# One attention kernel: 128 of 1,024 low-part columns on VectorE (was 256), and the residual step in one VectorE operation read from PSUM

## The chip, the cores and the metric

The kernel runs on one core of a Trainium2 chip. Its time is the device time of one execution in microseconds. The engines of the core are TensorE (PE; its weight loads are PEld), VectorE (DVE), ScalarE (ACT), GpSimd (POOL) and SyncE (SP), which issues the DMAs here. L12 is line 12 of the kernel.

## What is computed

Two layers over an image x of 2 x 256 x 64 x 64. The change touches the first one alone, a non-local attention with a residual:

```python
def conv1x1(x, w, b):
    return jnp.einsum('oc,bchw->bohw', w, x) + b[None, :, None, None]
theta = conv1x1(inp, w_theta, b_theta)
phi = conv1x1(inp, w_phi, b_phi)
g = conv1x1(inp, w_g, b_g)
L = CH * H                                  # 128 * 64 = 8192
th = theta.reshape(B, L, W)                 # W = 64
ph = jnp.swapaxes(phi.reshape(B, L, W), 1, 2)
gg = g.reshape(B, L, W)
attn = jax.nn.softmax(jnp.matmul(th, ph), axis=-1)
o = jnp.matmul(attn, gg).reshape(B, CH, H, W)
return conv1x1(o, w_out, b_out) + inp
```

The second layer (window attention, a 9 x 9 depthwise convolution, a projection and an MLP) is left as it was.

## The kernel before

The first layer is `nonlocal_part`. Per batch it first projects x (8 chunks), and then runs over 16 **groups** of 512 query rows; a group is 32 **units** of 256 keys. The state of a group stays in PSUM (`acc`). All engines run programs of their own and meet at semaphores; each executes its instructions in the order written.

One unit `u` of group `g` is, engine by engine:

- TensorE: `pair` multiplies 128 query rows with two stretches of 512 keys into `s_max` (L191). These scores serve only to find the row maxima of the **next** group, five units ahead (`LEAD`). Then `weigh(u)`: eight pairs of matmuls of the probabilities with the values, the high part (L214) and the low part `p_low` (L216). Then `score` for unit `u + 3`: four matmuls into `sT` (L200, L201).
- ScalarE: two exponentials of `sT` into `probs` for unit `u + 2` (L347). The upper halves of the fp32 words are the high part `p_high`.
- VectorE: `reduce_pair` takes the maximum of `s_max` (L511, `chunk_max`). There is one `s_max`, so the next `pair` waits for it (`pair_free`). Then `low_probs` computes `probs - p_high` for the first 256 of the unit's 1,024 columns (L517).
- GpSimd: `low_probs` does the same for the other 768 columns (L445), once both exponentials are there.

`SPLIT` is the border between the two shares. `weigh` waits for VectorE's share (`low_ready_d`) before its first 128 columns and for GpSimd's (`low_ready_p`) at column `SPLIT`. `probs` and `p_low` have four buffers, so the low parts are ready about two units ahead.

The end of a group is spread over the units of the next. ScalarE copies `acc` to `accs`; VectorE inverts the denominators at unit 1 (L535, `rden`); GpSimd adds the two parts of the sum at unit 1 (`sum_parts`, L455, `o_sum`) and multiplies with the inverse at unit 6 (`normalise`, L464, `o_grp`). At unit 9 TensorE multiplies with the output weights into the PSUM bank `misc` (`project_out`, L232). At unit 10 ScalarE adds the bias and copies `misc` to `yb` in two halves (`copy_out`, L376). At units 12 and 18 GpSimd adds one half each of `x_res` (`add_residual`, L472), giving `y`. SyncE loads `x_res` for a group once the `y` before is complete, and stores `y` (L174).

At unit 27 VectorE negates the maxima for the next group (`negate`, L529), and at unit 28 TensorE turns them into a row in `misc` (`shift_rows`), after a wait that `misc` has been read (`out_copied`). ScalarE writes them beside the queries (`write_shift`), and the scores of the next group contain the shift. The last group of a batch has no next one: its units have no `pair` and no reduction.

Of the kernel before, what the change touches and what calls it, by code (L numbers as in the profile page):

```python
# [7 lines left out]
ALU = mybir.AluOpType  # L8
ACT = mybir.ActivationFunctionType
X = mybir.AxisListType.X  # L10

P = 128  # L12
B, C, H, W = 2, 256, 64, 64
PIX = H * W
CH = C // 2
KT = C // P
# [30 lines left out]
VEC = {}  # L47
# [8 lines left out]
PAIRS_G = QT * KCH // 2  # L56
LEAD = 5
AHEAD = 3
SPLIT = 2 * P
STAGE_A = 3 * P  # L60
SCORE_BANK = [j % 3 for j in range(TILES - 1)] + [1]

# [6 lines left out]
def nonlocal_part(nc, x, wqk, bqk, wg, wout, vec, ident, x1):  # L69

    with ExitStack() as ctx:
        def sb(name, shape, dt=F32):
            return ctx.enter_context(nc.sbuf_tensor(name, shape, dt))

        def sem(name):
            return ctx.enter_context(nc.semaphore(name))
# [23 lines left out]
        o_sum = sb("o_sum", [P, QT * W])  # L100
        o_grp = sb("o_grp", [P, QT * W])
        x_res = sb("x_res", [P, KT, QT * W])
        yb = sb("yb", [P, KT, QT * W])
        y = sb("y", [P, KT, QT * W])

        sT = ctx.enter_context(nc.psum_tensor("sT", [P, 3, 512], F32))
# [34 lines left out]
        summed = sem("summed")  # L141
        normed = sem("normed")
        out_projected = sem("out_projected")
        out_copied = sem("out_copied")
        res_landed = sem("res_landed")
        y_ready = sem("y_ready")
        y_stored = sem("y_stored")
# [4 lines left out]
        @block.sync  # L152
        def _(sp):
            def load(b, i):

                for k in range(2):
                    sp.wait_ge(g_projected, b * CHUNKS + 2 * i + k + 1)
                    for kt in range(KT):
                        for copy in range(2):
                            sp.dma_start(x_ring[:, k, kt, :, copy], x[b, kt * P:(kt + 1) * P, bass.ts(  # L160
                                2 * i + k, CHUNK)].rearrange("p (r w) -> p r w", w=W)).then_inc(x_landed[k], 16)
            load(0, 0)
            for b in range(B):
                with sp.Fori(1, CHUNKS // 2) as i:
                    load(b, i)
                if b + 1 < B:
                    load(b + 1, 0)
                with sp.Fori(0, GROUPS) as g:

                    sp.wait_ge(y_ready, (b * GROUPS + g) * KT + 2)  # L170
                    sp.dma_start(x_res[:], x[b].rearrange("(k p) n -> p k n", p=P)[
                        :, :, bass.ts(g, QT * W)]).then_inc(res_landed, 16)
                    sp.wait_ge(y_ready, (b * GROUPS + g) * KT + 4)
                    sp.dma_start(x1[b].rearrange("(k p) n -> p k n", p=P)[:, :, bass.ts(g, QT * W)],  # L174
                                 y[:]).then_inc(y_stored, 16)
            sp.wait_ge(y_stored, 16 * (B * GROUPS + 1))

        @block.tensor
        def _(pe):
# [56 lines left out]
            def group(b, g, first, following):  # L236

                for u in range(UNITS):
                    p = u + LEAD
                    if p < PAIRS_G and following >= 1:  # L240
                        pair(b, g + 1, p)
                    elif p >= PAIRS_G and following >= 2:
                        pair(b, g + 2, p - PAIRS_G)
                    if u == 9 and not first:
                        project_out(b, g - 1)
                    if u == 0:
                        pe.wait_ge(acc_copied, b * GROUPS + g + 1)
                    weigh(b, g, u)
                    if u == 28 and following >= 1:
                        pe.wait_ge(out_copied, b * GROUPS + g + 1)  # L250
                        shift_rows(b, g + 1)
                    n = u + AHEAD
                    if n == UNITS and following >= 1:
                        pe.wait_ge(shift_ready, b * GROUPS + g + 2)
                    for k in range(2):
                        if n < UNITS:
                            score(b, g, 2 * n + k)
                        elif following >= 1:
                            score(b, g + 1, 2 * (n - UNITS) + k)
# [4 lines left out]
            with pe.Fori(0, B) as b:  # L264
# [47 lines left out]
                pe.wait_ge(ones_ready, 3)  # L312
                pe.wait_ge(g_ready, (b + 1) * CHUNKS + 1)

                pe.wait_ge(out_copied, b * GROUPS + 1)
                shift_rows(b, 0)
                pair(b, 1, 0)
                pe.wait_ge(shift_ready, b * GROUPS + 1)
# [14 lines left out]
        def _(act):  # L333
# [34 lines left out]
                act.wait_ge(rden_done, b * GROUPS + g + 1)  # L368
                nc.scalar.activation(accs[:], acc[:, :, 0:2 * VX], ACT.Identity).then_inc(acc_copied, 1)

            def copy_out(b, g):

                act.wait_ge(out_projected, b * GROUPS + g + 2)
                act.wait_ge(y_ready, (b * GROUPS + g) * KT + 2)
                for ct in range(KT):
                    last = nc.scalar.activation(yb[:, ct], misc[:, ct * QT * W:(ct + 1) * QT * W], ACT.Identity,  # L376
                                                bias=vec_sb[:, VEC["b_out"] + ct:VEC["b_out"] + ct + 1])
                last.then_inc(out_copied, 1)

            def group(b, g, first, following):  # L380
                for u in range(UNITS):
                    n = u + 2
                    for k in range(2):
                        if n < UNITS:
                            exponent(b, g, 2 * n + k)
                        elif following >= 1:
                            exponent(b, g + 1, 2 * (n - UNITS) + k)
                    if u == 10 and not first:
                        copy_out(b, g - 1)
                    if u == 20 and following >= 2:  # L390
                        stage(b, g + 2, slice(0, STAGE_A), PAIRS_G - 8, qm_staged_a)
                    if u == 28 and following >= 1:
                        write_shift(b, g + 1)
                    if u == 29 and following >= 2:
                        stage(b, g + 2, slice(STAGE_A, GROUP), PAIRS_G, qm_staged_b)
                copy_acc(b, g)

            with act.Fori(0, B) as b:
# [23 lines left out]
                    group(b, g, False, 2)  # L422
                group(b, GROUPS - 2, False, 1)
                group(b, GROUPS - 1, False, 0)
                copy_out(b, GROUPS - 1)

        @block.gpsimd
        def _(pool):

            for s, n in ((qk_biased, 1), (split_done, 1), (g_ready, 1), (normed, 1), (rden_done, 1), (summed, 1),  # L430
                         (out_projected, 1), (out_copied, 1), (acc_copied, 1), (first_free, 2), (pair_free, 1),
                         (pv_done, 4), (y_ready, 2), (y_stored, 16)):
                pool.sem_inc(s, n)


# [28 lines left out]
                nc.gpsimd.tensor_tensor(o_grp[:].rearrange("p (t w) -> p t w", w=W),  # L464
                                        o_sum[:].rearrange("p (t w) -> p t w", w=W), scale, ALU.mult).then_inc(normed, 1)

            def add_residual(b, g, ct):
                if ct == 0:
                    pool.wait_ge(out_copied, b * GROUPS + g + 2)
                    pool.wait_ge(res_landed, 16 * (b * GROUPS + g + 1))  # L470
                    pool.wait_ge(y_stored, 16 * (b * GROUPS + g) + 16)
                nc.gpsimd.tensor_tensor(y[:, ct], yb[:, ct], x_res[:, ct], ALU.add).then_inc(y_ready, 1)  # L472

            def group(b, g, first, following):
                for u in range(UNITS):
                    n = u + 2
                    if n < UNITS:
                        low_probs(b, g, n)
                    elif following >= 1:
                        low_probs(b, g + 1, n - UNITS)  # L480
                    if not first:
                        if u == 1:
                            sum_parts(b, g - 1)
                        if u == 6:
                            normalise(b, g - 1)
                        if u == 12:
                            add_residual(b, g - 1, 0)
                        if u == 18:
                            add_residual(b, g - 1, 1)

            with pool.Fori(0, B) as b:
                low_probs(b, 0, 0)
                low_probs(b, 0, 1)
                group(b, 0, True, 2)
                with pool.Fori(1, GROUPS - 2) as g:
                    group(b, g, False, 2)
                group(b, GROUPS - 2, False, 1)
                group(b, GROUPS - 1, False, 0)
                sum_parts(b, GROUPS - 1)
                normalise(b, GROUPS - 1)  # L500
                add_residual(b, GROUPS - 1, 0)
                add_residual(b, GROUPS - 1, 1)

        @block.vector
        def _(dve):
# [19 lines left out]
            def negate(b, g):  # L525
# [3 lines left out]
                nc.vector.tensor_reduce(neg_max[:], chunk_max[:].rearrange("p (t k) -> p t k", t=QT), X, ALU.max,  # L529
                                        negate=True).then_inc(neg_ready, 1)  # L530

            def invert(b, g):
                dve.wait_ge(acc_copied, b * GROUPS + g + 2)
                dve.wait_ge(normed, b * GROUPS + g + 1)
                nc.vector.reciprocal(rden[:].rearrange("p (b t) -> p b t", b=2).unsqueeze(3),  # L535
                                     accs[:].rearrange("p b (t w) -> p b t w", t=2)[:, :, :, W:W + 1]).then_inc(rden_done, 1)

            def group(b, g, first, following):
                for u in range(UNITS):
# [11 lines left out]
                        low_probs(b, g + 1, n - UNITS)  # L551
                    if u == 1 and not first:
                        invert(b, g - 1)

            first_flat = first_cm[:].rearrange("p k t -> p (k t)")
            dve.wait_ge(weights_landed, 16 * LOADS)
            nc.vector.tensor_copy(ident_bf[:], ident_sb[:]).then_inc(ident_ready, 1)
            with dve.Fori(0, B) as b:
# [59 lines left out]
                group(b, GROUPS - 2, False, 1)  # L618
                group(b, GROUPS - 1, False, 0)
                invert(b, GROUPS - 1)  # L620


def load_band(engine, taps, band, band_landed, n, s):
# [944 lines left out]
```

## Time and profile before

| | us |
|---|---|
| median of 3 runs | 3922.34 (3921.58 to 3924.42) |
| the profiled execution | 3924.8 |
| its span | 3923.0 |
| TensorE busy in the span | 3585.6 (91%) |
| VectorE busy | 2725.3 (69%) |
| ScalarE busy | 1822.8 (46%) |
| GpSimd busy | 1752.9 (45%) |

The attention layer takes up the first 2378 us or so of the span, and nearly all of GpSimd's work lies there. The busy shares are averages over stages with different limits. Inside the attention TensorE and VectorE are both busy for about 98% of the time (from 600 to 1000 us: 394.0 and 393.1 of 400), so the share doesn't tell which of them sets the pace. The time of a busy instruction includes time in which it stands still inside the engine.

### The profile page before, as it was taken

Reading aid. Unit: us, or ns where it says so; the run is one execution under the profiler, and the core shown is the slowest. Engines: PE = TensorE matmul, PEld = TensorE weight load, DVE = VectorE, ACT = ScalarE, POOL = GpSimd, SP = SyncE. Lnnn points to the kernel's source line nnn. Section 1 sums busy time; section 2 is a strip of 40 time slices with the busy share of each in tenths; the row PEclk is TensorE's granted clock in tenths of the full one; section 3 lists DMA queues with packets and bytes.
Section 4 is the critical chain, followed back from the end, with each engine's and each line's share of the span. In section 5 each row is a group of like instructions: output and inputs, shape, how many; then the busy total and the mean of one; then the engine's idle time right before and its main releaser. Section 6 shows DMA issues by size and latency. Waiting matters only on the chain. (4 is left out here: it accounts for less than half of the span.)

```text
span 3923.0 us, 86514 instructions
## 1 busy us (share of the span) xinstructions
PE 3585.6 (91%) x31060; PEld 2102.5 (54%) x31424; DVE 2725.3 (69%) x3079; ACT 1822.8 (46%) x3182; POOL 1752.9 (45%) x1295
## 2 busy tenths in 40 slices
PE   6899999999997899999999996888885698999999
PEld 4455555555565455555555564555555696434334
DVE  6899999999986899999999984556550005222221
ACT  3455555555564455555555563444442220323222
POOL 1377777777781277777777782222220000000000
PEclk9899999999999999999999997888887898999999
DMA  3100000000002000000000004111118992000000
GB/s 83 36 7 7 9 5 11 5 11 5 11 13 55 16 7 5 11 5 11 5 11 5 11 7 106 43 49 40 47 38 186 206 202 87 22 32 32 22 32 16
DMA packets 313513, 148.36 MB, mean 38 GB/s; under 512 B 272320, under 2 KB 291392, under 8 KB 312384
## 3 DMA queue, kind: packets, MB, share of 16 engines
q1 hardware_dynamic: 306656, 121.05, 13.2%
q10 hardware_dynamic: 6752, 25.91, 2.6%
q8 instruction: 67, 1.10, 0.1%
q14 instruction: 38, 0.31, 0.0%
HBM read 113.36 MB, written 33.55 MB: 37 GB/s over the span
## 5 line engine op out<-in xcount | busy, mean ns | idle before, releaser
L445 POOL TENSOR_TENSOR p_low<-probs 128x768 bf16<-128x768 f32 x1024 | 1509.0, 1476 | 748.4 <-ACT probs L347 748.2
L347 ACT ACTIVATE probs<-sT 128x512 f32<-128x512 f32 x2048 | 1112.4, 595 | 837.4 <-PE sT L201 836.0
L511 DVE TENSOR_REDUCE chunk_max<-s_max 128x1 f32<-128x1024 f32 x960 | 1164.3, 1213 | 43.9 <-PE s_max L191 39.6
L517 DVE TENSOR_TENSOR p_low<-probs 128x256 bf16<-128x256 f32 x1024 | 981.3, 958 | 32.7 <-ACT probs L347 30.8
L214 PE MATMUL acc<-g_sb,probs 128*128 128x129 bf16 x8192 | 866.8, 222 | 5.8 <-POOL p_low L445 5.8
L214 PEld LDWEIGHTS acc<-g_sb,probs 128*128 128x128 bf16 x8192 | 717.4, 97 | 225.9 <-issue 203.3
L216 PE MATMUL acc<-g_sb,p_low 128*128 128x65 bf16 x8192 | 828.8, 193 | 0.0
L201 PE MATMUL sT<-q,kl 128*128 (+1 forms) x2048 | 778.1, 380 | 19.0 <-issue 0.4
L216 PEld LDWEIGHTS acc<-g_sb,p_low 128*128 128x128 bf16 x8192 | 730.9, 98 | 11.3
L200 PE MATMUL sT<-q,kh 128*128 (+1 forms) x1698 | 645.9, 380 | 0.3
L191 PE MATMUL s_max<-kh,qm_staged 64*128 64x512 bf16 x1920 | 375.9, 388 | 17.0 <-DVE chunk_max L511 6.7
L191 PEld LDWEIGHTS s_max<-kh,qm_staged 64*128 64x128 bf16 x1920 | 92.1, 93 | 435.7 <-DVE chunk_max L511 409.5
L1169 PE MATMUL conv<-conv_v_ch,band 128*64 128x128 f32 x2560 | 200.1, 282 | 77.0 <-DMA band<-in_taps 42.3
L200 PEld LDWEIGHTS sT<-q,kh 128*128 128x128 bf16 x2048 | 199.9, 98 | 125.7 <-issue 2.5
L201 PEld LDWEIGHTS sT<-q,kl 128*128 128x128 bf16 x2048 | 200.8, 98 | 121.6 <-issue 1.4
L788 POOL TENSOR_TENSOR window_att<-window_att,window_amax 128x512 f32<-128x512 f32 x64 | 66.7, 1042 | 423.1 <-DVE window_amax L1035 421.8
L1169 PEld LDWEIGHTS conv<-conv_v_ch,band 128*64 128x64 f32 x2560 | 196.4, 138 | 80.8 <-issue 80.5
L1369 PE MATMUL mlp_ob<-mlp_hid,fc2w_sb 128*128 128x512 f32 x512 | 235.4, 592 | 0.0
L1179 DVE COPY gz<-conv 128x512 f32 x32 | 22.1, 691 | 259.7 <-PE conv L1169 259.7
L1369 PEld LDWEIGHTS mlp_ob<-mlp_hid,fc2w_sb 128*128 128x128 f32 x512 | 97.3, 190 | 122.5 <-issue 118.9
L1149 ACT ACTIVATE conv_v_ch<-conv_v_sb 128x576 f32 x64 | 73.6, 1199 | 191.2 <-PE conv L1169 161.7
L820 PE MATMUL window_pj<-window_xn,window_qkvw_sb 128*128 128x512 f32 x128 | 103.7, 986 | 53.7 <-ACT window_xn L922 53.7
(106 smaller groups left out, 3361.7 us busy)
## 6 DMA issues: line engine op xcount, KB each, us to landing
band<-in_taps SPq DMA_DIRECT2D x128, 320.0 KB, 6.0
x_ring<-in_x SPq DMA_DIRECT2D x64, 256.0 KB, 3.7
conv_v_sb<-v_scratch ACTq DMA_DIRECT2D x16, 1024.0 KB, 18.7
x_res<-in_x SPq DMA_DIRECT2D x32, 256.0 KB, 2.7
x_scratch<-y SPq DMA_DIRECT2D x32, 256.0 KB, 2.2
window_x_in<-x_scratch SPq DMA_DIRECT2D x16, 512.0 KB, 3.5
v_scratch<-window_vt SPq DMA_DIRECT2D x512, 16.0 KB
o_scratch<-window_o_sb ACTq DMA_DIRECT2D x16, 512.0 KB, 2.9
```

The costliest lines, as they stand in the source:

```text
L191: last = nc.tensor.matmul(s_max[:, half], qm[rows, t * P:(t + 1) * P], kh[rows, (c + half) * 512:(c + half + 1) * 512], start=True, stop=True)
L200: nc.tensor.matmul(sT[:, SCORE_BANK[j]], kh[:, ks], q1[:, qs], start=True, stop=False)
L201: nc.tensor.matmul(sT[:, SCORE_BANK[j]], kl[:, ks], q2[:, qs], start=False, stop=True).then_inc(scored, 1)
L214: nc.tensor.matmul(out, p_high[:, u % 4, cols], g_sb[:, 2 * u + k, :], start=u == 0 and k == 0 and t % 2 == 0, stop=False, skip_group_chec ...
L216: last = nc.tensor.matmul(out[:, 0:W + 1], p_low[:, u % 4, cols], g_sb[:, 2 * u + k, 0:W + 1], start=False, stop=False, skip_group_check=True)
L347: nc.scalar.activation(probs[:, u % 4, k * GROUP:(k + 1) * GROUP], sT[:, SCORE_BANK[j]], ACT.Exp).then_inc(exped, 1)
L445: nc.gpsimd.tensor_tensor(p_low[:, u % 4, SPLIT:], probs[:, u % 4, SPLIT:], p_high[:, u % 4, SPLIT:], ALU.subtract).then_inc(low_ready_p, 1)
L511: nc.vector.tensor_reduce(chunk_max[:, p:p + 1], s_max[:].rearrange("p h n -> p (h n)"), X, ALU.max).then_inc(pair_free, 1)
L517: nc.vector.tensor_tensor(p_low[:, u % 4, 0:SPLIT], probs[:, u % 4, 0:SPLIT], p_high[:, u % 4, 0:SPLIT], ALU.subtract).then_inc(low_ready_ ...
L820: last = nc.tensor.matmul(bank[:], qkvw_sb[:, kt, col:col + P], xn[:, kt], start=kt == 0, stop=kt == KT - 1)
L1169: last = nc.tensor.matmul(conv[s % 2][64 * kt:64 * kt + 64, c], band[:, s, kt, c, e], v_ch[:, s % 2, kt, c, :, 2 * e:2 * e + W], start=e = ...
L1369: last = nc.tensor.matmul(ob[ct][:], fc2w_sb[:, ft, ct * P:(ct + 1) * P], hid[:, ft], start=ft == 0, stop=ft == FT - 1)
```

## The change

`SPLIT` goes from 256 to 128: VectorE computes the low part of 128 columns of each unit and GpSimd that of 896. The wait for GpSimd's share in `weigh` moves with it, from the third to the second 128 columns.

The residual step leaves ScalarE and GpSimd. VectorE does it at unit 10 with two instructions that read `misc` in PSUM, add the bias (a scalar per partition in SBUF) and `x_res`, and write `y`. The buffer `yb` and the semaphore `out_copied` go; `y_ready` now counts one for a group, and what waited for `out_copied` waits for it.

```diff
-SPLIT = 2 * P
+SPLIT = P
...
-                    sp.wait_ge(y_ready, (b * GROUPS + g) * KT + 2)
+                    sp.wait_ge(y_ready, b * GROUPS + g + 1)
...
-                    sp.wait_ge(y_ready, (b * GROUPS + g) * KT + 4)
+                    sp.wait_ge(y_ready, b * GROUPS + g + 2)
...
                     if u == 28 and following >= 1:
-                        pe.wait_ge(out_copied, b * GROUPS + g + 1)
+                        pe.wait_ge(y_ready, b * GROUPS + g + 1)
                         shift_rows(b, g + 1)
...
-                    if u == 10 and not first:
-                        copy_out(b, g - 1)
...
-                        if u == 12:
-                            add_residual(b, g - 1, 0)
-                        if u == 18:
-                            add_residual(b, g - 1, 1)
...
+            def residual(b, g):
+                dve.wait_ge(out_projected, b * GROUPS + g + 2)
+                dve.wait_ge(res_landed, 16 * (b * GROUPS + g + 1))
+                dve.wait_ge(y_stored, 16 * (b * GROUPS + g) + 16)
+                for ct in range(KT):
+                    last = nc.vector.scalar_tensor_tensor(
+                        y[:, ct], misc[:, ct * QT * W:(ct + 1) * QT * W],
+                        vec_sb[:, VEC["b_out"] + ct:VEC["b_out"] + ct + 1], x_res[:, ct], ALU.add, ALU.add)
+                last.then_inc(y_ready, 1)
...
                     if u == 1 and not first:
                         invert(b, g - 1)
+                    if u == 10 and not first:
+                        residual(b, g - 1)
```

The order on VectorE around unit 10 of a group inside the loop over groups. In the rows, ISA and REGISTER_ALU are the waits. Before (a reduction and a low part by turns):

```order
L510 REGISTER_ALU
L511 TENSOR_REDUCE chunk_max<-s_max 128x1
L516 ISA
L517 TENSOR_TENSOR p_low<-probs 128x256
L510 REGISTER_ALU
L511 TENSOR_REDUCE chunk_max<-s_max 128x1
L516 ISA
L517 TENSOR_TENSOR p_low<-probs 128x256
```

And with the change:

```order
L483 REGISTER_ALU
L484 TENSOR_REDUCE chunk_max<-s_max 128x1
L489 ISA
L490 TENSOR_TENSOR p_low<-probs 128x128
L507 REGISTER_ALU
L508 ISA
L510 SCALAR_TENSOR_TENSOR y<-misc,vec_sb,x_res 128x256 x2
L483 REGISTER_ALU
L484 TENSOR_REDUCE chunk_max<-s_max 128x1
L489 ISA
L490 TENSOR_TENSOR p_low<-probs 128x128
```

The two residual instructions stand behind the low part of unit 12 and ahead of the reduction of pair 16.

GpSimd around unit 12 before:

```order
L444 ISA
L445 TENSOR_TENSOR p_low<-probs 128x768
L470 REGISTER_ALU
L471 ISA
L472 TENSOR_TENSOR y<-yb,x_res 128x256
L444 ISA
L445 TENSOR_TENSOR p_low<-probs 128x768
```

And with the change, from the multiplication of unit 6 on:

```order
L431 TENSOR_TENSOR p_low<-probs 128x896
L450 TENSOR_TENSOR o_grp<-o_sum,rden 128x256
L430 ISA
L431 TENSOR_TENSOR p_low<-probs 128x896
L430 ISA
L431 TENSOR_TENSOR p_low<-probs 128x896
```

Behind it GpSimd has only low parts until the next group.

## Rows read from the trace of the kernel before

**Rows 1.** The page, groups: line, engine, operation, count | busy us, mean ns | idle before.
```profile
L517 DVE TENSOR_TENSOR p_low<-probs 128x256 bf16<-128x256 f32 x1024 | 981.3, 958 | 32.7 <-ACT probs L347 30.8
```

**Rows 2.** Waits, 400 to 1000 us: us in total, times, longest.
```profile
PEld s_max L191 <- DVE chunk_max L511: 123.3, 274, 0.6
```

**Rows 3.** Timeline of one undisturbed unit: start, us, engine [idle before].
```profile
633.98 0.38 PE L201 MATMUL sT<-q,kl 128*128 x1
...
634.29 0.39 PE L191 MATMUL s_max<-kh,qm_staged 64*128 64x512 bf16 x2
634.72 1.22 DVE L511 TENSOR_REDUCE chunk_max<-s_max 128x1 f32<-128x1024 f32 x1 [0.76 <-PE s_max L191]
635.01 0.84 ACT L376 ACTIVATE yb<-misc,vec_sb 128x256 f32<-128x256 f32 x2
635.20 1.47 POOL L445 TENSOR_TENSOR p_low<-probs 128x768 bf16<-128x768 f32 x1 [1.52 <-ACT probs L347]
...
635.86 1.09 DVE L517 TENSOR_TENSOR p_low<-probs 128x256 bf16<-128x256 f32 x1
...
636.28 0.39 PE L191 MATMUL s_max<-kh,qm_staged 64*128 64x512 bf16 x2
636.87 1.21 DVE L511 TENSOR_REDUCE chunk_max<-s_max 128x1 f32<-128x1024 f32 x1
```

**Rows 4.** Timeline around GpSimd's first residual addition (unit 12).
```profile
640.61 0.91 POOL L472 TENSOR_TENSOR y<-yb,x_res 128x256 f32<-128x256 f32 x1
...
641.48 1.47 POOL L445 TENSOR_TENSOR p_low<-probs 128x768 bf16<-128x768 f32 x1
...
641.99 1.23 DVE L517 TENSOR_TENSOR p_low<-probs 128x256 bf16<-128x256 f32 x1
...
642.26 0.39 PE L191 MATMUL s_max<-kh,qm_staged 64*128 64x512 bf16 x2
...
643.15 1.21 DVE L511 TENSOR_REDUCE chunk_max<-s_max 128x1 f32<-128x1024 f32 x1
...
644.42 0.39 PE L191 MATMUL s_max<-kh,qm_staged 64*128 64x512 bf16 x2
```

**Rows 5.** Timeline: pairs around the negated maximum, then behind the shift.
```profile
602.78 0.39 PE L191 MATMUL s_max<-kh,qm_staged 64*128 64x512 bf16 x2
...
604.99 0.39 PE L191 MATMUL s_max<-kh,qm_staged 64*128 64x512 bf16 x2
...
609.20 0.39 PE L191 MATMUL s_max<-kh,qm_staged 64*128 64x512 bf16 x2
...
611.28 0.39 PE L191 MATMUL s_max<-kh,qm_staged 64*128 64x512 bf16 x2
```

**Rows 6.** Timeline around GpSimd's o_sum and the pairs behind it.
```profile
617.61 0.82 POOL L455 TENSOR_TENSOR o_sum<-accs 128x256 f32<-128x256 f32 x1
...
619.25 0.39 PE L191 MATMUL s_max<-kh,qm_staged 64*128 64x512 bf16 x2
...
621.33 0.39 PE L191 MATMUL s_max<-kh,qm_staged 64*128 64x512 bf16 x2
```

**Rows 7.** Durations by line: ns min/median/max, first and last start.
```profile
L445 POOL TENSOR_TENSOR p_low<-probs x1024: 1460/1466/1647, 145.4 to 2368.7; 128x768 bf16<-128x768 f32 x171
L472 POOL TENSOR_TENSOR y<-yb,x_res x64: 722/909/910, 246.3 to 2377.2; 128x256 f32<-128x256 f32 x64
```

**Rows 8.** Later stages: VectorE reading PSUM, beside GpSimd; two instructions; one's duration.
```profile
2700.02 1.04 POOL L788 TENSOR_TENSOR window_att<-window_att,window_amax 128x512 f32<-128x512 f32 x1 [1.49 <-DVE window_amax L1035]
...
2700.69 0.65 DVE L1031 TENSOR_TENSOR window_att<-window_sc,window_rpb_sb 128x512 f32<-128x512 f32 x1
...
3508.59 1.41 DVE L1479 SCALAR_TENSOR_TENSOR mlp_y<-mlp_ob,vec_sb,mlp_x 128x512 f32<-128x512 f32 x2 [6.43 <-PE mlp_ob L1369]
L1479 DVE SCALAR_TENSOR_TENSOR mlp_y<-mlp_ob,vec_sb,mlp_x x32: 740/746/752, 3355.6 to 3919.1; 128x512 f32<-128x512 f32 x32
```

**Rows 9.** Timeline: last group of the first batch; end of the stage.
```profile
1170.78 17.54 POOL L445 TENSOR_TENSOR p_low<-probs 128x768 bf16<-128x768 f32 x11
...
2376.54 1.40 POOL L472 TENSOR_TENSOR y<-yb,x_res 128x256 f32<-128x256 f32 x2 [3.33 <-ACT yb L376]
```

More of the change, by code:

```diff
@@ L102, in nonlocal_part @@
         x_res = sb("x_res", [P, KT, QT * W])
-        yb = sb("yb", [P, KT, QT * W])
         y = sb("y", [P, KT, QT * W])
@@ L143, in nonlocal_part @@
         out_projected = sem("out_projected")
-        out_copied = sem("out_copied")
         res_landed = sem("res_landed")
@@ L313, in _ @@
                 pe.wait_ge(g_ready, (b + 1) * CHUNKS + 1)
-                pe.wait_ge(out_copied, b * GROUPS + 1)
+                pe.wait_ge(y_ready, b * GROUPS + 1)
                 shift_rows(b, 0)
@@ L369, in copy_acc @@
                 nc.scalar.activation(accs[:], acc[:, :, 0:2 * VX], ACT.Identity).then_inc(acc_copied, 1)
[L371 to L378, printed above, removed]
             def group(b, g, first, following):
@@ L424, in _ @@
                 group(b, GROUPS - 1, False, 0)
-                copy_out(b, GROUPS - 1)
         @block.gpsimd
@@ L430, in _ @@
             for s, n in ((qk_biased, 1), (split_done, 1), (g_ready, 1), (normed, 1), (rden_done, 1), (summed, 1),
-                         (out_projected, 1), (out_copied, 1), (acc_copied, 1), (first_free, 2), (pair_free, 1),
-                         (pv_done, 4), (y_ready, 2), (y_stored, 16)):
+                         (out_projected, 1), (acc_copied, 1), (first_free, 2), (pair_free, 1),
+                         (pv_done, 4), (y_ready, 1), (y_stored, 16)):
                 pool.sem_inc(s, n)
@@ L465, in normalise @@
                                         o_sum[:].rearrange("p (t w) -> p t w", w=W), scale, ALU.mult).then_inc(normed, 1)
[L467 to L472, printed above, removed]
             def group(b, g, first, following):
@@ L500, in _ @@
                 normalise(b, GROUPS - 1)
-                add_residual(b, GROUPS - 1, 0)
-                add_residual(b, GROUPS - 1, 1)
         @block.vector
@@ L620, in _ @@
                 invert(b, GROUPS - 1)
+                residual(b, GROUPS - 1)
 def load_band(engine, taps, band, band_landed, n, s):
```

## Prediction

> **What bounds the kernel now.** I read the page's list of groups first, then the waits inside the attention stage, then the timeline of single units, because a change of 0.1 us per unit can only be seen there. The stage has 1,024 units (2 batches x 16 groups x 32). In each, GpSimd and VectorE share the low parts: GpSimd's piece has 768 columns and takes 1.466 us in the median [rows 7], VectorE's has 256 and takes 0.958 us on average [rows 1]. That second number is the one to stop at: 256 columns should not cost nearly as much as 768.
>
> The waits say that TensorE's load of the pair of maximum scores waited 123.3 us, 274 times, for VectorE's reduction [rows 2]. Taken at its word VectorE would be the bound. The timeline corrects it. At 634.29 the pair starts 0.31 us behind the last score matmul (633.98), although VectorE had been idle for 0.76 us, waiting for this very pair [rows 3]. So 0.31 us is TensorE's own step, and the 1.99 us from one pair to the next (634.29 to 636.28) is TensorE's own period. **TensorE bounds the undisturbed unit**; VectorE follows closely.
>
> How closely: in an undisturbed unit the pair starts at 0; GpSimd's piece starts at 0.91 (635.20) and ends at 2.38; VectorE's piece starts at 1.57 and ends at 2.66; the next reduction starts at 2.58 (636.87), takes 1.21 and ends at 3.79; the next pair but one is due at 3.98 [rows 3]. Where the pair really waits for a reduction, it starts 0.06 behind its end (reduction to 644.36, pair at 644.42) [rows 4]. The slack is thus 3.98 - 3.79 - 0.06 = 0.13 to 0.14 us.
>
> The second reading: VectorE's piece always ends 0.27 us behind the end of GpSimd's. 635.20 + 1.47 + 0.28 = 636.95 for a duration of 1.09; 641.48 + 1.47 + 0.27 = 643.22 for one of 1.23 [rows 3, 4]. It was not slowed; it **stood still until GpSimd's instruction was over** and then took the time of its 256 columns. What times VectorE is GpSimd's end, not VectorE's own columns.
>
> Where the slack is used up, TensorE is late. The sign is a distance of pairs over 1.99. Per group: 0.22 at the negated maximum (602.78 to 604.99) [rows 5], 0.09 behind the shift (609.20 to 611.28) [rows 5], 0.09 behind o_sum [rows 6], somewhat less behind o_grp, and 0.17 behind each of the two residual additions (642.26 to 644.42) [rows 4]. Together about 0.8 us a group.
>
> **The change part by part.** *Split.* GpSimd gets 128 columns more. No 896-column piece is in the trace. The lower bound is the slope between its 256-column addition, 0.722 us where nothing disturbs it [rows 7], and the 768 columns: (1.466 - 0.722) / 512 = 1.45 ns a column, 0.18 us. The upper bound is in proportion: 1.466 / 6 = 0.24 us. I take 0.20, nearer the slope, since an instruction has a fixed part. VectorE's stretch behind GpSimd's end falls by half of 0.27, 0.13 us. Net, VectorE's piece ends 0.07 **later** in each unit, though it is half as large. The slack covers that: 0.14 - 0.07 leaves 0.07, so an undisturbed unit costs nothing. If the cover went, each further 0.01 us would cost some 9 us.
>
> By the Trainium skill (GPSIMD Engine Reference, Elementwise — side-by-side cycle accounting) a two-input GpSimd operation of 2,048 fp32 columns takes 4,497 ns; that would be an estimated 0.28 us for 128 columns. The undisturbed unit would just lose its slack, and the time would be an estimated 3963 us. Our rows, at most 1.9 ns a column with everything in it, speak for less.
>
> *Places already late* pay the delay in full. Negated maximum and shift: +0.07 each. At o_sum and o_grp two GpSimd pieces lie in a row with a small operation between them: 2 x 0.20. Against it, the small operation now starts to work 0.13 earlier (it is itself held up by VectorE's stretch: the addition takes 0.909 in the middle, 0.722 at least [rows 7]), and VectorE's last stretch is 0.13 shorter: 0.40 - 0.27 = +0.13 each.
>
> *Residual off GpSimd.* Both additions go, and with them the two late pairs: -0.34 us. ScalarE's two copies go as well (635.01 to 635.85 [rows 3]); they ended before the score matmuls that lead to its next exponential, due some 2 us behind those of 633.98, and give nothing inside a group.
>
> *Residual onto VectorE*, in unit 10 between its piece for unit 12 and the reduction of pair 16. The nearest row is a pair of the same operation with 512 columns: 1.41 us for two, one taking 0.746 [rows 8], so a step of 0.664. With 256 columns fewer (0.27 at the rate above) that is a step of 0.40 and a duration of 0.48. The reduction of pair 16 starts two steps later, 0.80 us. It is queued behind the residual on VectorE, and pair 17 on TensorE waits for it. The waits that the residual brings (the projection, x_res landed, y stored) are over long before: the projection is a unit older, the loads a group. In numbers: GpSimd's piece 635.20 + 1.67 = 636.87, VectorE's to 637.00, the residual from 636.92 to 637.80, the reduction 637.72 to 638.93, the pair 638.99 instead of 638.27: **+0.72 us**. Nothing covers it: TensorE's long project_out step lies ahead of reduction 15, and VectorE spends that time idle (the 0.76 us).
>
> *Sum of a group:* 0.07 + 0.07 + 0.13 + 0.13 - 0.34 + 0.72 = +0.78. Groups with both pairs and a residual: 14 a batch, 28; 28 x 0.78 = **+21.8 us**.
>
> *Last group of a batch.* It has no pairs and TensorE is faster, so GpSimd works without a break, 17.54 us for 11 pieces, 1.595 each [rows 9]: 1.42 of its own and 0.17 behind VectorE. New: +0.20 - 0.12 = +0.08, times 32 = 2.6; less two additions (2 x 0.87) and 2 x 0.13: +0.6, twice: +1.1 us. *End of the stage:* 0.84 on ScalarE [rows 3], a handover and 1.40 on GpSimd [rows 9] become 0.88 on VectorE: -1.6 us.
>
> Total: 21.8 + 1.1 - 1.6 = +21.3 us. The profiled execution took 3924.8 us and would take 3946; it lies 2.5 us above the median of the runs, so from the median: 3922.3 + 21.3 = **3943.6 us**. With 0.18 and 0.24 us for the new columns, and 0.66 to 1.0 us for the residual, the same sum gives 3936 to 3955.
>
> **The rivals.** (a) *Faster:* VectorE and GpSimd share their way to SBUF at a reduced rate and VectorE's half-sized piece takes half the time, some 0.47. It then ends 0.5 us before the next pair can be reduced; all late pairs of today vanish (-0.78 a group), and the residual fits almost whole into the gap and the slack (+0.03). 28 x -0.75 = -21: 3901 us. It wins if VectorE's piece is no longer tied to GpSimd's end. Against it stands the constant 0.27 to 0.28 behind that end for durations of 1.09 and 1.23 [rows 3, 4]. The Trainium skill (SBUF — State Buffer, Who interferes with whom) has the pair of ports as an exclusive lock, held for a whole instruction; by that rule, too, this rival would fall.
>
> (b) *Places cancel:* the residual's delay is mostly absorbed, because the piece ahead of it gets to SBUF before GpSimd or because its two instructions overlap more. At +0.3 instead of 0.72 a group gets +0.36, and with the lower price of the columns about +0.15: 3926 to 3932, around 3928. For it: the price of the residual is scaled, not seen.
>
> (c) *The residual is held up too:* it reads x_res and the bias from SBUF. If its second instruction has to stand until GpSimd's next piece is over (near 638.9), reduction 16 ends at 640.36 and the pair comes 2.1 us late: 0.06 + 2.1 = 2.15 a group, 60 us: 3982 us. Against it: an addition with one input in PSUM took 0.65 us for 512 columns while GpSimd was busy from 2700.02 to 2701.06 [rows 8]; it did not stand still.
>
> (d) *The 0.27 is a fixed cost,* not the time of the columns. Then all 0.20 go against a slack of 0.14: 0.06 in every undisturbed unit (1.6 a group), and 0.13 more at each late place, 0.27 at the double ones: about 3.3 a group, 93 us: 4015 us.
>
> **How the numbers follow.** Forecast 0.54; (a) 0.14; (b) 0.16; (c) 0.10; (d) 0.06. A measurement of this kernel tells about 0.2%, 7.8 us, from no change: 3914.5 to 3930.2 us. Faster: (a) and 0.02 of (b), 0.16. Same: 0.10 of (b). Slower: 0.54 + 0.04 + 0.10 + 0.06 = 0.74. The range leaves out (a) and (d), 0.20, and runs from 3918 to 3985; the forecast's own is 3936 to 3955.
>
> **What the new profile would show.** GpSimd's piece near 1.67; VectorE's 128 columns ending 0.13 behind it, with a mean of some 0.9, hardly less than now; an undisturbed period still 1.99; pair 17 about 0.7 late in every group; no lateness at units 12 and 18. A VectorE mean near 0.5 would say (a); a residual instruction of over 1 us (c); a period over 2.0 in plain units (d), or a GpSimd piece of over 1.74.

## The result and the profile after

| | us |
|---|---|
| before | 3922.61 (3921.58 to 3924.42, 4 executions) |
| changed | 3950.13 (3945.63 to 3953.86, 4 executions) |
| ratio, 95% interval | 1.0069 (1.0052 to 1.0087) |
| profiled execution, its span | 3945.63, 3943.8 |

The changed kernel is slower by 27.5 us; 3943.6 was forecast. The profiled execution was the fastest of the four, and its span is 20.8 us above that of before. Timed again over five executions (the last experiment below), the changed kernel lies 25.5 us above the kernel before.

From the page of the changed kernel, the groups of the two low parts (in answer to [rows 1]; columns: line, engine, operation, count, busy us, mean ns, idle before):

```profile
L431 POOL TENSOR_TENSOR p_low<-probs 128x896 bf16<-128x896 f32 x1024 | 1721.2, 1683 | 622.3 <-ACT probs L345 617.9
...
L490 DVE TENSOR_TENSOR p_low<-probs 128x128 bf16<-128x128 f32 x1024 | 960.9, 938 | 30.6 <-ACT probs L345 30.6
```

VectorE has half as many columns as before and the instruction takes 0.938 us on average instead of 0.958. In the median it is 0.935 instead of 0.936 (ns min/median/max, before and changed):

```profile
L517 DVE TENSOR_TENSOR p_low<-probs x1024: 409/936/1608, 148.8 to 2367.5; 128x256 bf16<-128x256 f32 x171
```

```profile
L490 DVE TENSOR_TENSOR p_low<-probs x1024: 274/935/1505, 147.9 to 2391.8; 128x128 bf16<-128x128 f32 x171
```

GpSimd's takes 1.683 instead of 1.476. The waits from 400 to 1000 us have hardly moved ([rows 2] had 123.3 us, 274 times, 0.6 at most):

```profile
PEld s_max L189 <- DVE chunk_max L484: 129.7, 271, 1.2
```

Only the longest one has doubled. Beside it TensorE now has 9.5 us, 27 times, in which the matmuls of the pair wait for the same reduction; before there was no such group. The rest is in the timeline of the changed kernel (start, us, engine, line, operation, names; idle before): an undisturbed unit first, then the pairs around the negated maximum, the pairs behind o_sum, and the place of the residual.

```profile
602.39 0.39 PE L189 MATMUL s_max<-kh,qm_staged 64*128 64x512 bf16 x2
...
603.30 1.68 POOL L431 TENSOR_TENSOR p_low<-probs 128x896 bf16<-128x896 f32 x1 [0.32 <-ACT probs L345]
...
604.19 0.94 DVE L490 TENSOR_TENSOR p_low<-probs 128x128 bf16<-128x128 f32 x1
...
604.38 0.39 PE L189 MATMUL s_max<-kh,qm_staged 64*128 64x512 bf16 x2
...
605.05 1.21 DVE L484 TENSOR_REDUCE chunk_max<-s_max 128x1 f32<-128x1024 f32 x1
...
606.37 0.39 PE L189 MATMUL s_max<-kh,qm_staged 64*128 64x512 bf16 x2
...
608.66 0.39 PE L189 MATMUL s_max<-kh,qm_staged 64*128 64x512 bf16 x2 [0.23 <-DVE chunk_max L484]
...
623.01 0.39 PE L189 MATMUL s_max<-kh,qm_staged 64*128 64x512 bf16 x2
...
625.24 0.39 PE L189 MATMUL s_max<-kh,qm_staged 64*128 64x512 bf16 x2 [0.16 <-DVE chunk_max L484]
...
638.35 0.39 PE L189 MATMUL s_max<-kh,qm_staged 64*128 64x512 bf16 x2
...
639.27 1.68 POOL L431 TENSOR_TENSOR p_low<-probs 128x896 bf16<-128x896 f32 x1 [1.47 <-ACT probs L345]
...
639.93 1.17 DVE L490 TENSOR_TENSOR p_low<-probs 128x128 bf16<-128x128 f32 x1
...
640.34 0.39 PE L189 MATMUL s_max<-kh,qm_staged 64*128 64x512 bf16 x2
...
641.02 0.86 DVE L510 SCALAR_TENSOR_TENSOR y<-misc,vec_sb,x_res 128x256 f32<-128x256 f32 x2
641.81 1.21 DVE L484 TENSOR_REDUCE chunk_max<-s_max 128x1 f32<-128x1024 f32 x1
...
643.07 0.39 PE L189 MATMUL s_max<-kh,qm_staged 64*128 64x512 bf16 x2 [0.66 <-DVE chunk_max L484]
```

What to see, against [rows 3 to 6]:

- The undisturbed unit, one in which no pair is late, still takes 1.99 us (602.39 to 604.38). VectorE's low part stands until GpSimd's ends (603.30 + 1.68 = 604.98) and ends 0.15 later, at 605.13. The next reduction starts 0.67 behind its pair's start (605.05 against 604.38), where it was 0.59 before. The slack has shrunk, not gone.
- Negated maximum: 2.29 us from pair to pair (606.37 to 608.66), before 2.21. Behind o_sum: 2.23 (623.01 to 625.24), before 2.08.
- Residual: the low part ends at 641.10, two residual instructions follow, the reduction starts at 641.81 and ends at 643.02. The pair starts at 643.07, 2.73 behind the one before: 0.74 late.

Three durations (ns min/median/max), the first two the sizes that the prediction had to scale, in answer to [rows 7, 8]:

```profile
L431 POOL TENSOR_TENSOR p_low<-probs x1024: 1674/1681/1732, 145.4 to 2393.1; 128x896 bf16<-128x896 f32 x171
...
L510 DVE SCALAR_TENSOR_TENSOR y<-misc,vec_sb,x_res x64: 466/470/485, 241.5 to 2400.6; 128x256 f32<-128x256 f32 x64
...
L441 POOL TENSOR_TENSOR o_sum<-accs x32: 637/692/693, 222.0 to 2396.4; 128x256 f32<-128x256 f32 x32
```

Where the time went can be counted over the whole stage. I took the distances between the starts of all pairs from the timeline and added up what each has above 1.993 us (those between 2.03 and 2.9 us; about 6 us of each sum, 28 x 0.22, is the shift's own work on TensorE). This **lateness** is used for the experiments too.

| kernel | lateness, us | start of the last pair |
|---|---|---|
| before | 29.4 | 2308.56 |
| changed | 52.3 | 2331.67 |

The lateness grew by 22.9 us and the last pair starts 23.1 us later. Two distances in the sum of before, 1.2 us of it, are not VectorE's: from 145 to 170 us, the first units of the stage, TensorE's granted clock, which is either 2.4 or 1.2 GHz, was on average 0.81 of the higher level before and 0.93 here. Without them the lateness grew by 24.1 us. The length of a whole group shows the change without that stretch. The pair behind the output projection starts at 634.29 and again at 700.01 before, and at 638.35 and 704.95 here. All 26 groups that can be measured in this way take 65.71 to 65.72 us before and 66.58 to 66.60 here: **+0.88 us a group**, and 28 x 0.88 = 24.6 us.

Behind the last pair, the last group is 1.5 us longer (up to the last o_sum, 63.26 to 64.76) and the end of the stage 1.5 us shorter. The stages after the attention took 2.3 us less in this execution than in that of before, with the same instructions; among all profiled executions here they vary between 1542.8 and 1551.1 us. A few microseconds of any single difference are that.

### The profile page after: what moved, and what is told of

Read it like the earlier page. It is cut to its first block and busy times, and to the rows that moved or that the text cites. A ratio compares the mean times of both kernels' runs of the same rounds, so it can differ in the third digit from the quotient of the medians.

```text
span 3943.8 us, 86387 instructions
## 1 busy us (share of the span) xinstructions
PE 3586.7 (91%) x31060; PEld 2102.9 (53%) x31424; DVE 2734.1 (69%) x3143; ACT 1800.4 (46%) x3118; POOL 1904.6 (48%) x1231
## 5 line engine op out<-in xcount | busy, mean ns | idle before, releaser
L431 POOL TENSOR_TENSOR p_low<-probs 128x896 bf16<-128x896 f32 x1024 | 1721.2, 1683 | 622.3 <-ACT probs L345 617.9
L490 DVE TENSOR_TENSOR p_low<-probs 128x128 bf16<-128x128 f32 x1024 | 960.9, 938 | 30.6 <-ACT probs L345 30.6
```

The costliest lines, as they stand in the source:

```text
L431: nc.gpsimd.tensor_tensor(p_low[:, u % 4, SPLIT:], probs[:, u % 4, SPLIT:], p_high[:, u % 4, SPLIT:], ALU.subtract).then_inc(low_ready_p, 1)
L490: nc.vector.tensor_tensor(p_low[:, u % 4, 0:SPLIT], probs[:, u % 4, 0:SPLIT], p_high[:, u % 4, 0:SPLIT], ALU.subtract).then_inc(low_ready_ ...
```

## Experiments

Times are medians. The kernel before, run beside them, had 3923.73 us beside the first four, 3923.96 beside the next four and 3924.77 beside the last.

| kernel | us | ratio to before, 95% interval | lateness, us |
|---|---|---|---|
| e1: split 128/896 alone | 3952.86 | 1.0071 (1.0055 to 1.0088) | 51.0 |
| e2: residual on VectorE alone | 3926.73 | 1.0011 (1.0002 to 1.0021) | 37.0 |
| e3: changed, residual one step earlier | 3929.25 | 1.0013 (1.0003 to 1.0022) | 32.4 |
| e4: changed, VectorE's low part with one SBUF input | 3899.75 | 0.9932 (0.9916 to 0.9949) | 8.3 |
| e5: split 512/512, residual early on VectorE | 3895.20 | 0.9923 (0.9909 to 0.9936) | 8.3 |
| e6: split 384/640, residual early on VectorE | 3896.53 | 0.9925 (0.9910 to 0.9940) | 10.7 |
| e7: before, split 512/512 alone | 3897.63 | 0.9930 (0.9915 to 0.9945) | 8.8 |
| e8: changed, split 512/512 | 3906.91 | 0.9953 (0.9938 to 0.9968) | 23.6 |
| e9: changed, again | 3950.23 | 1.0067 (1.0054 to 1.0081) | 53.6 |

### The two parts one by one

e1, on the kernel before:

```diff
-SPLIT = 2 * P
+SPLIT = P
```

> The kernel before with the split at 128/896 alone; the residual stays on ScalarE and GpSimd. Theory (VectorE's low part stands still until GpSimd's instruction is over, so GpSimd's 0.21 us more per piece delays it, and its own 128 columns less give back 0.13): undisturbed units stay at 1.99 us; a group loses 0.08 at the negated maximum, 0.08 behind the shift, and 0.13 to 0.17 behind each of the four small GpSimd operations (o_sum, o_grp, two residual additions), together 0.7 to 0.85 us; 28 groups 20 to 24 us, the two last groups of a batch some 4 us more: 3945 to 3951 us. Rival (rate shared, only the residual on VectorE makes the changed kernel slower): the smaller VectorE piece removes late pairs, 3900 to 3920 us.

It took 3952.86 us, 29.1 above the kernel before and 2 above the upper end of what the theory gave. The rival, by which the smaller VectorE piece takes late pairs away, is out by over 30 us. Timeline of e1 around the first residual addition on GpSimd (VectorE's rows, then GpSimd's, are from the same stretch):

```profile
646.06 0.78 POOL L472 TENSOR_TENSOR y<-yb,x_res 128x256 f32<-128x256 f32 x1
646.80 3.37 POOL L445 TENSOR_TENSOR p_low<-probs 128x896 bf16<-128x896 f32 x2
...
647.31 1.32 DVE L517 TENSOR_TENSOR p_low<-probs 128x128 bf16<-128x128 f32 x1
648.55 1.21 DVE L511 TENSOR_REDUCE chunk_max<-s_max 128x1 f32<-128x1024 f32 x1
...
649.82 0.39 PE L191 MATMUL s_max<-kh,qm_staged 64*128 64x512 bf16 x2 [0.27 <-DVE chunk_max L511]
```

The piece behind the addition runs to 648.48, VectorE's to 648.63, the reduction to 649.76; the pair follows at 649.82, 2.32 us behind the one before. That is 0.33 late, where [rows 4] had 0.17; it is 0.33 behind the second addition too. Behind o_sum and o_grp the growth is the same 0.16.

e2, on the changed kernel:

```diff
-SPLIT = P
+SPLIT = 2 * P
```

> The changed kernel with the split back at 256/768: only the residual step is moved to VectorE. Theory: the two late pairs behind GpSimd's additions go (-0.34 us a group), pair 17 is 0.80 - 0.14 = 0.66 us late; +0.32 us a group, 9 us; the last groups and the end of the stage give back about 5 us: 3924 to 3929 us. Rival (the residual's place costs nothing and the larger GpSimd piece is the whole loss): 28 x -0.34 and the 5 us, 3905 to 3910 us.

3926.73 us, 3.0 above before, inside the theory's 3924 to 3929. In the timeline of e2 the residual and the reduction behind it:

```profile
636.89 0.86 DVE L510 SCALAR_TENSOR_TENSOR y<-misc,vec_sb,x_res 128x256 f32<-128x256 f32 x2
637.67 1.21 DVE L484 TENSOR_REDUCE chunk_max<-s_max 128x1 f32<-128x1024 f32 x1
...
638.94 0.39 PE L189 MATMUL s_max<-kh,qm_staged 64*128 64x512 bf16 x2 [0.58 <-DVE chunk_max L484]
```

The reduction would have started at 636.89 and starts 0.78 later; the pair is 2.65 behind the one before, 0.66 late. The two parts do not add up: 29.1 + 3.0 = 32.1, both together 25 to 28. With the wider GpSimd piece, each addition on GpSimd costs 0.33 instead of 0.17, so taking the two away is worth 0.66 a group, nearly what the residual costs on VectorE (0.74).

### The place of the residual

e3, on the changed kernel; unit 10 has the residual at its head:

```diff
                 for u in range(UNITS):
+                    if u == 10 and not first:
+                        residual(b, g - 1)
                     p = u + LEAD
...
                     if u == 1 and not first:
                         invert(b, g - 1)
-                    if u == 10 and not first:
-                        residual(b, g - 1)
```

> The changed kernel with the residual on VectorE one step earlier, at the head of unit 10, ahead of the reduction of pair 15 instead of behind the low part of unit 12. VectorE idles there for 0.84 us while TensorE runs the output projection. Theory: the residual fills that idle time, the reduction of pair 15 starts at most 0.15 us later, which the slack of the next pair takes; the 0.74 us late pair of every group goes, 28 x 0.74 = 21 us: 3926 to 3931 us against 3950 of the changed kernel. Rival (the residual is held up by its waits or by GpSimd, wherever it stands): no gain, 3945 to 3953 us.

3929.25 us, 21 less than the changed kernel, and 19.9 us of lateness less. VectorE's timeline in e3:

```profile
634.30 0.86 DVE L510 SCALAR_TENSOR_TENSOR y<-misc,vec_sb,x_res 128x256 f32<-128x256 f32 x2
635.23 1.23 DVE L484 TENSOR_REDUCE chunk_max<-s_max 128x1 f32<-128x1024 f32 x1
636.37 1.17 DVE L490 TENSOR_TENSOR p_low<-probs 128x128 bf16<-128x128 f32 x1
637.46 1.21 DVE L484 TENSOR_REDUCE chunk_max<-s_max 128x1 f32<-128x1024 f32 x1
```

The same two instructions of 0.86 us now end at 635.16, before the reduction can start anyway (635.23). It is no more late than without them. The work is the same; two instructions earlier, ahead of a reduction and a low part, it costs nothing. So the residual's waits are no part of its price. GpSimd was idle while the two ran here (from 634.23 to 635.71); that it doesn't hold them up is read from the changed kernel, where 60 of the 64 overlap with its next piece and none takes over 0.485 us.

### Why VectorE's low part takes 0.94 us

e4, on the changed kernel:

```diff
-                nc.vector.tensor_tensor(p_low[:, u % 4, 0:SPLIT], probs[:, u % 4, 0:SPLIT], p_high[:, u % 4, 0:SPLIT],
-                                        ALU.subtract).then_inc(low_ready_d, 1)
+                nc.vector.tensor_reduce(p_low[:, u % 4, 0:SPLIT], probs[:, u % 4, 0:SPLIT].unsqueeze(2), X,
+                                        ALU.max).then_inc(low_ready_d, 1)
```

> The changed kernel, but VectorE's low part of 128 columns is a reduction over an axis of length one of probs alone: one SBUF input instead of two, same 128 columns, same bf16 output. It leaves out the subtraction of the high part for these columns. Theory (the wait for GpSimd comes with the second SBUF input): the instruction takes about 0.27 us instead of 0.94, ends before GpSimd's does, the late pairs at the negated maximum, behind the shift, o_sum and o_grp go nearly all (0.29 + 0.17 + 0.23 + 0.21 = 0.9 us a group less about 0.1) and the residual's pair is late by 0.80 - 0.30 - some 0.4 of idle time = 0.1 instead of 0.74: 28 x 1.4 = 40 us, near 3910 us. Rival (VectorE is slowed by something else, such as waiting for the exponentials): the instruction stays at 0.94 us and the time at 3950.

The duration (ns min/median/max) of VectorE's instruction in e4, then its timeline:

```profile
L490 DVE TENSOR_REDUCE p_low<-probs x1024: 272/276/289, 148.7 to 2345.7; 128x128 bf16<-128x128 f32 x171
```

```profile
593.22 1.68 POOL L431 TENSOR_TENSOR p_low<-probs 128x896 bf16<-128x896 f32 x1 [0.31 <-ACT probs L345]
...
593.88 0.28 DVE L490 TENSOR_REDUCE p_low<-probs 128x128 bf16<-128x128 f32 x1
594.30 0.39 PE L189 MATMUL s_max<-kh,qm_staged 64*128 64x512 bf16 x2
594.73 1.23 DVE L484 TENSOR_REDUCE chunk_max<-s_max 128x1 f32<-128x1024 f32 x1 [0.58 <-PE s_max L189]
...
596.29 0.39 PE L189 MATMUL s_max<-kh,qm_staged 64*128 64x512 bf16 x2
```

It runs from 593.88 to 594.16, in the middle of GpSimd's instruction (593.22 to 594.90), and none of 1,024 took over 0.289 us. Same columns, same moment, same GpSimd piece; what is gone is the second SBUF input. The operation is another one too, a maximum instead of a subtraction. That this makes the difference is unlikely by [rows 8]: a TENSOR_TENSOR on VectorE with one of its inputs in PSUM was not held up beside GpSimd either (0.65 us for 512 columns). VectorE then has 0.58 us to spare in an undisturbed unit, which is still 1.99 us long (594.30 to 596.29), and nearly all lateness goes (8.3 us left, 6 of it the shift).

The time fell to 3899.75 us, 10 below the 3910 expected. A group takes 64.94 us, 1.65 less than in the changed kernel where I expected 1.4: neither the pair behind the residual nor that behind the negated maximum is late at all. That is 28 x 0.25 = 7 us, and the last groups of the two batches, which I had left out, are 1.6 us shorter each. By the Trainium skill (SBUF — State Buffer, Who interferes with whom) VectorE with two SBUF inputs contends with a GpSimd instruction that reads SBUF; with at most one, and outside its modes with two ports, it does not. These rows agree: 0.94 against 0.28 us.

### The border in the other direction

e5, on the changed kernel, with the edit of e3 and

```diff
-SPLIT = P
+SPLIT = 4 * P
```

> Split 512/512, the residual on VectorE at the head of unit 10. Theory (GpSimd's end times VectorE): GpSimd's piece takes 1.47 - 2 x 0.215 = 1.04 us and ends 1.95 behind the pair, VectorE's 512 columns end 0.53 behind that, at 2.48, so the reduction can start with its pair's scores at 2.43, earlier than today's 2.58. Undisturbed units stay at 1.99; all late pairs go (52 us of lateness in the changed kernel, of which 6 belong to the shift itself), and the last groups of the batches are no longer bound by GpSimd: 3893 to 3902 us. Rival (VectorE's own columns count, and 512 of them make it the bound): an undisturbed unit of over 2.0 us, 3950 us or more.

e6 is the same with `SPLIT = 3 * P`.

> Split 384/640, the residual on VectorE at the head of unit 10. Theory: GpSimd's piece 1.25 us, ends at 2.16; VectorE's 384 columns end 0.40 behind, at 2.56; slack 0.24 instead of 0.14. The late pairs at o_sum, o_grp and behind the shift go, the negated maximum keeps about 0.1: 3898 to 3908 us. Rival (VectorE's columns count): slower than the kernel before, 3930 us or more.

Both are faster than either kernel: 3895.20 and 3896.53 us (expected 3893 to 3902 and 3898 to 3908, the second missed by 1.5). Of the gain some 20 and 18 us come from the pairs. From the last pair of a batch to the end of GpSimd's last piece it is 58.3 and 58.5 us instead of 61.8, twice 3.5 and 3.3 us; the expectation for 384 columns had not counted that. From the timeline of e5:

```profile
609.17 1.04 POOL L431 TENSOR_TENSOR p_low<-probs 128x512 bf16<-128x512 f32 x1 [0.96 <-ACT probs L345]
...
609.83 0.93 DVE L490 TENSOR_TENSOR p_low<-probs 128x512 bf16<-128x512 f32 x1
...
610.25 0.39 PE L189 MATMUL s_max<-kh,qm_staged 64*128 64x512 bf16 x2
610.68 1.23 DVE L484 TENSOR_REDUCE chunk_max<-s_max 128x1 f32<-128x1024 f32 x1
```

VectorE's instruction takes 0.93 us, the same as with a quarter of the columns: it starts to work when GpSimd is done (610.21) and ends 0.55 later, at 610.76. The next reduction starts 0.43 behind its pair, as early as in [rows 3], where VectorE had been idle and waited for the scores. With 384 columns (e6) VectorE's instruction takes 0.933 us in the median and ends 0.41 behind GpSimd's. The rival, by which 512 columns make VectorE the bound, is out: the unit stays at 1.99 us.

e7 is the kernel before with 512/512:

```diff
-SPLIT = 2 * P
+SPLIT = 4 * P
```

> The kernel before with the split at 512/512 alone; the residual stays on ScalarE and GpSimd. Theory: GpSimd has 0.95 us free in each unit, enough for a small operation without delaying its next piece, so the residual additions make no pair late: 3895 to 3904 us, the same as with the residual on VectorE, within 4 us. Rival (the additions on GpSimd cost 0.17 us each wherever GpSimd ends): 10 us above the same split with the residual on VectorE.

3897.63 us, 2.4 above e5 with intervals that overlap. Once GpSimd has room, its residual additions make no pair late, and it doesn't matter which engine has them.

e8 is the changed kernel with 512/512, the residual where the change put it:

```diff
-SPLIT = P
+SPLIT = 4 * P
```

> The changed kernel, its residual where it is, with the split at 512/512. Theory: the residual delays the reduction by 0.80 us; the slack is now 0.30 and there is no gap ahead, so pair 17 is some 0.45 to 0.5 late instead of 0.74; 13 us above the same split with the residual one step earlier: 3906 to 3915 us. Rival (the place is free once GpSimd ends early): no difference from the earlier place.

In its timeline:

```profile
632.36 0.86 DVE L510 SCALAR_TENSOR_TENSOR y<-misc,vec_sb,x_res 128x256 f32<-128x256 f32 x2
633.15 1.21 DVE L484 TENSOR_REDUCE chunk_max<-s_max 128x1 f32<-128x1024 f32 x1
...
634.41 0.39 PE L189 MATMUL s_max<-kh,qm_staged 64*128 64x512 bf16 x2 [0.42 <-DVE chunk_max L484]
```

3906.91 us, 11.7 above e5; the pair behind is 2.49 us from the one before, 0.50 late, which 28 times gives 14 us. The residual delays the reduction by the same 0.8 us in e2, e8 and the changed kernel; 0.66, 0.50 and 0.74 of it reach TensorE, the rest is slack.

### The size of the loss

> The changed kernel as it is, timed again. The two traces put 23.1 us more into the attention stage, the median of the first four executions is 27.5 us above the kernel before. Theory (all of the cost is the lateness of the pairs): over more executions 20 to 27 us above the kernel before. Rival (a further 4 us or more that the trace of the first execution did not have): 28 us or more.

25.5 us above before, inside the 20 to 27. In this execution's trace the lateness is 53.6 us, and the last pair starts at 2334.59, 26.0 us later than before. A group takes 66.59 us, as in the first trace. So the attention stage alone accounts for the loss, and no further cost is needed; the 27.5 us of the first medians is within its own interval (20.4 to 34.1 us).

## Why the prediction was right, and where its sizes were off

The forecast was 3943.6 us with 3918 to 3985 as the range; 3950.1 was measured. The mechanism held at the places that were read; several sizes were too small.

| step, us a group | forecast | measured |
|---|---|---|
| GpSimd's 128 columns more | 0.20 | 0.215 (1.681 - 1.466) |
| undisturbed unit | 1.99 | 1.99 |
| negated maximum, behind the shift | +0.07 each | +0.08 each |
| o_sum | +0.13 | +0.15 to 0.17 |
| o_grp | +0.13 | +0.16 |
| two additions off GpSimd | -0.34 | -0.34 |
| residual on VectorE | +0.72 | +0.74 |
| sum | +0.78 | +0.88 |

- **TensorE's own step of 0.31 us** in front of a pair is not a wait for VectorE: e4 settles it. VectorE idles for 0.58 us in each unit there, and the unit is still 1.99 us long.
- **VectorE is timed by GpSimd's end.** e4 shows the cause, e5 the consequence in the other direction. Rival (a), sharing at a reduced rate, is out: 128, 256, 384 and 512 columns all take 0.93 to 0.94 us in the median. Where the instruction takes longer, as the 1.09 us of [rows 3], VectorE was there earlier and stood longer.
- **The stretch behind GpSimd's end is the columns' own time:** 0.15 us for 128, 0.28 for 256 (the prediction read 0.27), 0.41 for 384, 0.55 for 512. Before, 1,020 of the 1,024 instructions overlap with one of GpSimd, and all of these end 0.28 behind it, within 0.015 us. Rival (d), a fixed cost, is out.
- **The residual is not held up by GpSimd:** two instructions, 0.86 us together, while GpSimd's next piece started at 641.26. Rival (c) is out. Rival (b), mostly absorbed, is out at this place; one step earlier (e3) it is what happens.
- **Mis-sized terms.** The sum per group was 0.78 and the rows show 0.88: at o_sum and o_grp two GpSimd pieces count, so what each is longer than I took (0.015 us) counts twice. 28 x 0.10 = 2.8 us. The last group of a batch grew by 1.4 us in either batch (from the last pair to the end of GpSimd's last piece, 61.8 to 63.2), not 0.6. Its pieces follow one another in 1.69 us, not 1.67 (38.78 us for 23), which is 0.3 of the difference; the rest was not looked into. The stage's end gave 1.5 of the 1.6 us.
- **The estimate from the Trainium skill** (GPSIMD Engine Reference, Elementwise — side-by-side cycle accounting), 0.28 us for 128 columns and 3963 us, was too high: the rows have 0.215.
- **The 23 us of the first trace and the 26.0 of the second** differ at the start of the stage. The full groups are equal in both. From 145 to 170 us the granted clock was 0.93 in the first trace, 0.80 in the second and 0.81 before, and the first group is through 1.9 us earlier where it was 0.93. The other 1.1 us arises between the two batches; why stays open.

One thing the forecast did not say. It priced the split at +0.40 and the residual at +0.38 a group, as if each stood alone. Measured alone, the split costs 29.1 us and the residual 3.0. The -0.34 for the additions is the price of before; at the new split they would have cost 0.66. The total is the same by either book, but only the experiments show that **taking back the split removes all but 3 us of the loss, and taking back the residual removes nothing**. Moving the residual one step earlier removes most of it too (e3).

## What to carry to other kernels

When an instruction's time doesn't change with its size, suspect that it waits inside the engine, and look for what always ends a fixed stretch before it. For VectorE's low part, with two inputs in SBUF, that was the end of GpSimd's; then the work is balanced by where GpSimd ends. Taking 128 columns off VectorE gave back 0.13 us and gave GpSimd 0.215 more, so VectorE ended later. And a step that is moved onto an engine costs what its place costs: the same 0.86 us were worth 21 us of the kernel's time behind one low part and nothing two instructions earlier, where the engine was idle.

## What the runs showed of the hardware that was not expected

GpSimd's subtraction (fp32 minus every second bf16, bf16 out) is a straight line over four sizes. The durations for 512 columns (e5) and 640 (e6); 768 is in [rows 7] and 896 above:

```profile
L431 POOL TENSOR_TENSOR p_low<-probs x1024: 1036/1039/1484, 146.4 to 2340.6; 128x512 bf16<-128x512 f32 x171
```

```profile
L431 POOL TENSOR_TENSOR p_low<-probs x1024: 1248/1254/1567, 146.4 to 2344.6; 128x640 bf16<-128x640 f32 x171
```

1.039, 1.254, 1.466, 1.681: 0.214 us for 128 columns each time, 1.67 ns a column, and 0.18 us besides. GpSimd stands still as well, for a two-input instruction of VectorE that is ahead of it. The same o_sum of 256 columns takes 0.692 us in the median with 128 columns on VectorE, 0.823 with 256, 0.957 with 384 and 1.090 with 512. With one input on VectorE (e4) none takes over 0.643:

```profile
L441 POOL TENSOR_TENSOR o_sum<-accs x32: 637/640/643, 223.4 to 2350.1; 128x256 f32<-128x256 f32 x32
```

```profile
L441 POOL TENSOR_TENSOR o_sum<-accs x32: 637/1090/1090, 222.2 to 2342.9; 128x256 f32<-128x256 f32 x32
```

The first line is from e4, the second from e5. And a unit of TensorE needs 1.99 us with VectorE idle for over a quarter of it: a group doesn't go below the 64.94 us of e4, so what the split can give back there is 0.78 us a group, 22 us. The other 7 us of e5 are the last groups of the batches, where GpSimd works without a break.
